# A recurrent loop on three engines written out as straight code

## The edit

The `Fori` over iterations 1 to 15 becomes a Python loop on TensorE, ScalarE and VectorE: the body is emitted 15 times, `j` is a number, and every semaphore wait in it is on a constant. VectorE's helper `early`, which moved two counts into registers ahead of their waits, goes. The loops of SyncE (`sp.Fori`) and GpSimd (`pool.Fori`) stay. Operations, their order on each engine and their tiles are as before.

```diff
--- before.py
+++ after.py
@@ -708,7 +708,7 @@
             pe.wait_ge(ld["wh"], 16 * 4)
             pe.wait_ge(ld["y"], 16)
             iteration(0, True)
-            with pe.Fori(1, NPAIR) as j:
+            for j in range(1, NPAIR):
                 iteration(j, False)
             def Y(a, i):
                 return banks[4 * a + i]
@@ -925,7 +925,7 @@
             act.wait_ge(ld["y"], 16)
             act.activation(h_half[:, :, :], y_feat[:, :, :], ACT.Copy, scale=0.5).then_inc(half0_ok, 1)
             iteration(0, True)
-            with act.Fori(1, NPAIR) as j:
+            for j in range(1, NPAIR):
                 iteration(j, False)
             for slot in range(BLK):
                 for pos in range(2):
@@ -1142,18 +1142,6 @@
                     dve.wait_ge(f_x[par], 16 * half + 16)
                     dve.tensor_tensor(xo[:, par, :], yo[:, :], xt[:, par, :], ALU.add).then_inc(fs["o"], 1)
 
-            rh_reg = [dve.alloc_register(f"rh_count{m}") for m in range(2)]
-            zc_reg = [dve.alloc_register(f"zc_count{m}") for m in range(2)]
-
-            def early(counts, regs, constant=False):
-
-
-                if constant:
-                    return counts
-                for reg, count in zip(regs, counts):
-                    dve.reg_mov(reg, count)
-                return [dve.snap(reg) for reg in regs]
-
             def iteration(j, peeled):
                 for s in range(2 * BLK):
                     t3_, t2_, t1_, q = 96 * j + 3 * s, 64 * j + 2 * s, 32 * j + s, 8 * j + s // CHUNK
@@ -1162,7 +1150,7 @@
                     with_ffn = not peeled or b == 1
                     nf = 2 * j + b - 1
                     dve.wait_ge(half0_ok, 1) if first else dve.wait_ge(half_ok, t1_)
-                    rh_counts = early([t2_ + m + 1 for m in range(2)], rh_reg)
+                    rh_counts = [t2_ + m + 1 for m in range(2)]
 
                     for m in range(2):
                         dve.wait_ge(tr_ok, t2_ + m + 1)
@@ -1186,7 +1174,7 @@
 
                         dve.wait_ge(fs["T1"], 2 * j + b - 1)
 
-                    zc_counts = early([t3_ + m + 2 for m in range(2)], zc_reg, peeled)
+                    zc_counts = [t3_ + m + 2 for m in range(2)]
                     for m in range(2):
                         dve.wait_ge(cand_ok, t2_ + m + 1)
                         dve.scalar_tensor_tensor(zc[:, m, :], tz[:, m, :], 1.0, cand[:, m, :], ALU.add,
@@ -1211,7 +1199,7 @@
 
             iteration(0, True)
             dve.wait_ge(ld["b1"], 32)
-            with dve.Fori(1, NPAIR) as j:
+            for j in range(1, NPAIR):
                 iteration(j, False)
             def mix_weights(bt):
 
```

## What the kernel has to compute

```python
def step(h, inp):                       # 512 times, each needs the h before
    x_t, prop = inp
    comb = jnp.concatenate([x_t, h], axis=-1)
    z = jax.nn.sigmoid(comb @ Wz + bz)
    r = jax.nn.sigmoid(comb @ Wr + br)
    comb2 = jnp.concatenate([x_t, r * h], axis=-1)
    h_cand = jnp.tanh(comb2 @ Wh + bh)
    h_new = (1.0 - z) * h + z * h_cand
    h_next = jnp.where(prop, jnp.tanh(h_new @ Wp + bp), h_new)   # every 4th step
    return (h_next, h_new)
...
x = x + ffn0(gru(x, cond))     # ffn0: two quantized linear layers, 256 -> 1024 -> 256, gelu between
x = x + ffn1(mix(x, cond))     # three blocks of linear, layernorm, gelu, linear
```

## Baseline

| what | value |
| --- | --- |
| time, median of 3 | 1790.64 us (1790.49 to 1792.66) |
| profiled execution, span | 1789.5 us |
| PE busy | 1670.9 us, 93%, 36268 matmuls |
| DVE busy | 1064.7 us, 59% |
| ACT busy | 785.2 us, 44% |
| chain that ended last, by engine | PE 76%, issue 10%, DVE 4%, POOLq 4%, ACT 3%, POOL 3% |
| instructions in all | 91717 |

### One profiled run, no edit

The page is one execution under the profiler, slowest core; times in us unless marked ns, Lnnn a source line. Parts: engine busy times, 40 slices in busy tenths (PEclk is TensorE's granted clock), DMA queues, the critical chain, the costliest instruction groups (busy, mean ns, idle before and its releaser), DMA issues.

```text
span 1789.5 us, 91717 instructions
## 1 busy us (share of the span) xinstructions
PE 1670.9 (93%) x36268; PEld 1408.2 (79%) x36268; DVE 1064.7 (59%) x7566; ACT 785.2 (44%) x4289; POOL 240.3 (13%) x647
## 2 busy tenths in 40 slices
PE   7899989898989898989898989898989899799998
PEld 7778878787878787878787878787878787576775
DVE  6677656566666666656566656666666666122222
ACT  2244444444444444444444444444444444334433
POOL 2211111111101011111111111111111111111111
PEclk6555555555555555555555555555555555899999
DMA  4200000000000000000000000000000001010100
GB/s 142 64 7 13 13 14 13 14 13 14 13 14 13 14 13 14 13 14 13 14 13 14 13 13 14 8 13 11 16 11 13 14 13 37 25 48 0 48 24 24
DMA packets 33590, 36.36 MB, mean 20 GB/s; under 512 B 3250, under 2 KB 30646, under 8 KB 33079
## 3 DMA queue, kind: packets, MB, share of 16 engines
q1 hardware_dynamic: 33078, 29.53, 5.3%
HBM read 21.13 MB, written 8.39 MB: 16 GB/s over the span
## 4 chain that ended last, share of the span: by engine, by line
PE 76%; issue 10%; DVE 4%; POOLq 4%; ACT 3%; POOL 3%; DMA 0%; SPq 0%; DVEq 0%; ACTq 0%
PE bank L424 72%; ACT u_t L872 2%; PE bank L802 1%; POOLq L398 1%; DVE zc L1192 1%; POOL st L402 1%; PE bank L493 1%; PE bank L461 1%; DVE f_mx L1123 1%; POOLq L400 1%; ACT tz L903 1%; POOL st L389 1%; DVE h_hi L1196 1%; POOLq L403 1%; PE bank L469 0%
## 5 line engine op out<-in xcount | busy, mean ns | idle before, releaser
L424 PEld LDWEIGHTS bank<-h_hi,wpart 128*128 128x128 bf16 x10668 | 355.8, 105 | 150.8 <-DVE h_hi L1196 138.0
L424 PE MATMUL bank<-h_hi,wpart 128*128 128x8 f16 x10668 | 421.4, 169 | 17.1 <-DVE h_hi L1196 13.4
L424 PE MATMUL bank<-h_lo,wpart 128*128 128x8 f16 x7112 | 317.9, 168 | 0.4 <-DVE h_lo L1201 0.4
L1169 DVE SCALAR_TENSOR_TENSOR rh_hi<-tr,h_half 128x8 f16<-128x8 f32 x1024 | 167.2, 167 | 253.6 <-ACT tr L901 245.6
L424 PE MATMUL bank<-x_blk,wx 128*128 128x128 f32 x792 | 278.5, 458 | 7.8 <-DMA wx<-in_Wh 7.8
L424 PEld LDWEIGHTS bank<-h_lo,wpart 128*128 128x128 bf16 x7112 | 258.3, 104 | 0.5 <-DVE h_lo L1201 0.5
L424 PE MATMUL bank<-rh_hi,wpart 128*128 128x8 f16 x6096 | 248.9, 170 | 2.4 <-DVE rh_hi L1169 2.0
L901 ACT ACTIVATE tr<-bank 128x8 f32<-128x8 f32 x1024 | 146.6, 178 | 157.2 <-PE bank L424 152.7
L424 PEld LDWEIGHTS bank<-x_blk,wx 128*128 128x128 f32 x792 | 202.7, 318 | 14.3 <-DMA wx<-in_Wh 7.8
L424 PEld LDWEIGHTS bank<-rh_hi,wpart 128*128 128x128 bf16 x6096 | 207.5, 105 | 4.2 <-DVE rh_hi L1169 3.2
L1192 DVE SCALAR_TENSOR_TENSOR zc<-tz,cand 128x8 f32<-128x8 f32 x1024 | 126.6, 165 | 132.7 <-ACT cand L910 121.8
(11 more groups left out here) (150 smaller groups left out, 2297.2 us busy)
## 6 DMA issues: line engine op xcount, KB each, us to landing
x_blk<-in_xT SPq DMA_DIRECT2D x33, 128.0 KB, 2.2
xt<-in_xrows SPq DMA_DIRECT2D x32, 128.0 KB, 2.0
mixed<-xo SPq DMA_DIRECT2D x32, 128.0 KB, 1.8
out<-result SPq DMA_DIRECT2D x8, 512.0 KB, 2.9
x<-mixed SPq DMA_DIRECT2D x12, 256.0 KB, 4.4
hm<-in_qT SPq DMA_DIRECT2D x6, 256.0 KB
hm<-in_scT SPq DMA_DIRECT2D x12, 128.0 KB
x<-in_w1T SPq DMA_DIRECT2D x1, 1024.0 KB, 7.4
```

Source lines behind the costliest of these rows:

```text
L424: return pe.matmul(o, l, r, start=start, stop=True, skip_group_check=True)
L1169: dve.scalar_tensor_tensor(rh_hi[:, m, :], tr[:, m, :], 1.0, h_half[:, m, :], ALU.add, ALU.mult).then_inc(rhh_ok, 1)
```

## On the chip

The kernel now needs 2.3% less time.

The changed kernel takes 1749.64 us (1748.46 to 1751.38), the kernel before 1791.3 us beside it. The ratio is 0.9769, 95% interval 0.9755 to 0.9782: faster by about 42 us, where 74 us had been forecast.

The account below looks back on a forecast made before the run. The prediction took the long chain of products within each block, plus the jumps between pairs of blocks, to set the time. Removing 14 jumps gave 1790.6 - 73.5 = 1717 us, range 1703 to 1736, with nothing booked for constants or fetching.

Parts of the forecast that it names:

- The jumps' price: At the end of each pair of blocks: a jump costs 5.25 us of the end-setting path, 14 cost 73.5 us.
- Only products and jumps counted on the chain: Within a block: the long chain is products, not idle sequencers, so nothing booked for counts that become constants; arithmetic stays.
- Straight-line fetching costs nothing: Instruction queue: nothing booked, as the body is already fetched anew every pass and TensorE never ran short between jumps.
- strongest way to the other side: Without a loop, fetch stalls 3.35 us in each of 30 blocks, adding 100 us: 1818 us; slower given 0.05.
- TensorE's jump as the one that counts: After each of 14 jumps TensorE idles twice, 66.7 us in all; one pair shows 3.35 and 1.76 us.
- a higher granted clock: Whole kernel: closing gaps could raise the clock and bring the time below the range; rows showed no sign; no size given.

## Afterwards

### Why the prediction was wrong

**The main cause of the outcome, outright.** The change has two effects. It takes away the jumps of three engines at 14 boundaries of iterations, some 73 us. And it gives back 32 us, because nearly every step is 0.067 us longer: on VectorE the wait for ScalarE's reset tanh turned into an instruction of its own. The traces show both. From step 32 to step 512, measured between VectorE's `h_hi` operations, it is 1371.0 us before, 1330.1 us after, and 1297.9 us in the changed kernel with VectorE's two waits swapped: 73.1 us gone with the jumps, and 32.2 us, 480 times 0.067 us, come back. The net gain, 40.9 us, is all but 0.7 us of what the profiled executions differ by (1789.5 and 1747.9 us).

**The jumps' price: right.** The prediction read 5.25 us for each of 14 jumps, 73.5 us, from the length of a block with a jump less one without. With the change made but the register moves kept between VectorE's two waits, the kernel took 1717.3 us beside 1789.1 us before, 72 us less. The traces give 73.1 us. The prediction's 1717 us is thus the time of that kernel, and not of the changed one.

**Only products and jumps counted on the chain: here it failed.** The prediction booked nothing for the counts that become constants, since the long chain within a block is products and not idle sequencers. That argument looked for time that constants might save and did not ask what else stood between the waits. Before, VectorE waited on `half_ok` (the halved state of the step before), moved two counts into registers, and then waited on `tr_ok` (the reset gate's tanh), to form `rh_hi`, the high part of `r*h`. The wait on `half_ok` rode on the register instruction, and that on `tr_ok` on the `rh_hi` operation itself. With the registers gone the two waits are neighbours in front of one operation. The one written last, `tr_ok`, became an `EVENT_SEMAPHORE` instruction on VectorE's sequencer, and `rh_hi` starts 0.280 us after the tanh starts where it was 0.210 us. TensorE's first weight load on `rh_hi` starts 0.22 us behind the start of `rh_hi` in each of the last 480 steps, before and after (0.219 to 0.228 and 0.218 to 0.224 us), so nothing hides the 0.07 us. The diff shows it: the helper that went stood exactly between the two waits, in iteration 0 as well.

Three runs bear this out. With the two waits merely swapped in the changed kernel it took 1716.2 us instead of 1749.6 us, with as many instructions. With the registers kept it took 1717.3 us. And in the kernel before, loops and all, one wait that has always held, put ahead of the wait on the tanh, made it 1824.9 us from 1789.1 us. The trace of the changed kernel has 512 `EVENT_SEMAPHORE` instructions on the line of this wait (L1156). Both waits are for one engine, ScalarE, on two of its semaphores, and the separate one costs 0.07 us in each step.

**Straight-line fetching costs nothing: right.** The prediction's strongest way to the other side was a stall of the fetch in every block. After the change no "issue" is left in the waits of TensorE's products, where it was 66.7 us, and with the swapped waits, in straight code too, the step is the old one of 2.433 us. The kernel before has 3.35 us of idle TensorE right behind one jump.

**TensorE's jump as the one that counts: only in part.** The prediction explained the price of a jump by TensorE's two gaps alone. The figure held because all three engines lost their jump. With TensorE's loop alone written out the kernel took 1756.2 us, a gain of 33 us and not 72. In the kernel before the first instructions behind one jump start at 870.78 us on TensorE, 870.84 us on ScalarE and 870.97 us on VectorE, side by side; with TensorE's jump gone ScalarE's shows as 2.29 us of idle time.

**The clock.** The prediction named a higher granted clock, from the gaps closing, as a way below its range. The gaps closed and the clock stayed at 0.50 in the recurrent stretch.

**The range.** 1703 to 1736 us left room for the size of the jump, and none for a cost of a few hundredths of a microsecond in each step. With 512 steps in a row each 0.01 us a step is 5 us.

What stays open: why the separate wait costs 0.07 us is not shown, only where it lies, between the end of the tanh and the start of `rh_hi` (0.03 us before, 0.10 us after). Writing out ScalarE's and VectorE's loops alone was not tried.

### What to carry to other kernels

Where a change takes instructions from between two waits, look at what now stands side by side in front of the next operation, and put the wait for the event that comes last first in the text: in this build that one stayed on the operation and the other became the separate instruction (1716.2 us that way round, 1749.6 us the other). In a recurrence, price every hand-over between engines per step and multiply; 0.067 us a step took back 32 of the 73 us that 14 jumps had cost here. TensorE's jump hid those of ScalarE and VectorE here (33 us gained without it, 72 us without all three), so write out all the engines of the chain or be ready for only part of the gain.

### What the runs showed of the hardware

- A separate wait on VectorE's sequencer (`EVENT_SEMAPHORE`, 512 times, 21 ns median) for the later of two events, ahead of `rh_hi`: from the start of ScalarE's tanh to the start of `rh_hi` it was 0.280 us in the changed kernel and 0.279 us in the loop kernel with one wait more, and 0.210 and 0.211 us in the kernel before and with the registers kept, which have no such instruction there. With the waits swapped the separate one was met 0.47 us (median) before `rh_hi` began; there it was 0.210 us, and the time was 1716.2 us with it, 1717.3 us without.
- The 14 jumps of the kernel before: TensorE is idle 3.05 to 3.37 us behind each and, a little later, a further 1.21 to 1.77 us, 66.7 us in all. With TensorE's loop alone written out its products show neither gap as "issue"; what makes the second one is not shown. In that kernel ScalarE shows 2.29 us of idle time with its input ready, behind its own jump at the boundary shown above.
- The jump instructions in the trace of the kernel before (15 each, median): 3.78 us on TensorE (L711), 45 ns on ScalarE (L928), 63 ns on VectorE (L1214).
